# A second expert dispatch whose scatters are reordered and whose last batches are routed in halves

## The edit

Units are now eleven: five batches of 8 tiles, and the last three batches as six halves of 4 tiles, of which each ends with a step. In a unit all second choices are scattered first, then all first choices. The first choices of a unit wait until the second choices of the unit before have landed (two semaphores in turn, seconds0 and seconds1); nothing else waits for landings up to the end, but for the one scatter at which half of the tiles is through. Scatters are dealt out from one list: in each step up to 2 ahead of the pow, and behind it as many as make up to 10 in the step.

VectorE's choice for a unit comes in the step behind the one that ends it (odd steps too, now), its slots one step later. xn is signalled in halves of a step, and the ranks of the last unit stand ahead of the last attention matmuls. TensorE waits for wg1 only ahead of the first logits. VectorE makes bo_r before kf, and waits for rows_stored before it. half_dispatched is now one increment by GpSimd.

```diff
-        units = [(b * TB, TB) for b in range(NB - 1)] + [((NB - 1) * TB, TB // 2), ((NB - 1) * TB + TB // 2, TB // 2)]
+        whole = NB - 3
+        units = [(b * TB, TB) for b in range(whole)] + [(h * TB // 2, TB // 2) for h in range(2 * whole, 2 * NB)]
+        NU = len(units)
+        due = [(u, k, t0 + m) for u, (t0, nt) in enumerate(units) for k in (1, 0) for m in range(nt)]
+        def ending(step):
+            return [u for u, (t0, nt) in enumerate(units) if (t0 + nt) // 4 - 1 == step]
+        def placed(u, turn):
+            return sum(nt for t0, nt in units[turn:u + 1:2])
...
-                        sp.wait_ge(sem("half_dispatched"), 16 * NT)
+                        sp.wait_ge(sem("half_dispatched"), 1)
...
-            def put1(u, first, last):
...
-                if first == 0 and u:
-                    late = t0 > NT // 2
-                    pool.wait_ge(sem("dispatched1" if late else "half_dispatched"), 16 * 2 * (t0 - late * (NT // 2)))
...
+            def put1(first, last):
+                for s_ in range(first, last):
+                    u, k, i = due[s_]
+                    t0, nt = units[u]
+                    if k == 1 and i == t0:
+                        pool.wait_ge(sem("slot1"), u + 1)
+                        pool.wait_ge(sem("n1"), (t0 + nt) // 2)
+                    if k == 0 and i == t0 and u:
+                        pool.wait_ge(sem(f"seconds{(u - 1) % 2}"), 16 * placed(u - 1, (u - 1) % 2))
+                    if k == 0 and i == t0 == NT // 2:
+                        pool.wait_ge(sem("firsts1"), 16 * i)
+                        pool.sem_inc(sem("half_dispatched"), 1)
+                    nc.gpsimd.indirect_dma_start(disp, bass.IndirectOffsetOnAxis(ap=slot1[:, i, k:k + 1], axis=0),
+                                                 xn[:, i, :], None).then_inc(sem(f"seconds{u % 2}" if k else "firsts1"), 16)
+            out = ready = 0
             for n in range(2 * NB):
-                if n % 2:
-                    put1((n - 5) // 2, 12, 16)
-                    if n == 2 * NB - 1:
-                        put1((n - 3) // 2, 0, 2)
-                    pows(n)
-                    put1((n - 3) // 2, 2 if n == 2 * NB - 1 else 0, 4)
-                else:
-                    put1((n - 4) // 2, 4, 8)
-                    pows(n)
-                    put1((n - 4) // 2, 8, 12)
-            put1(NB - 2, 4, 16)
-            put1(NB - 1, 0, TB)
-            put1(NB, 0, TB)
+                ready += sum(2 * units[u][1] for u in ending(n - 2))
+                early = min(ready, out + 2)
+                put1(out, early)
+                pows(n)
+                out = min(ready, early + 8)
+                put1(early, out)
+            put1(out, 2 * NT)
...
-            pe.wait_ge(sem("wg1_in"), 16)
             pe.wait_ge(sem("ey"), Q0)
             end_xT(0)
...
-            dve.wait_ge(sem("consts1"), 9)
             dve.wait_ge(sem("ey"), Q0)
-            y.mark(v.tensor_scalar(kf[:, 0, :], ff[:, 0, :], -1.0, float(E * CAP), ALU.mult, ALU.add))
...
+            dve.wait_ge(sem("rows_stored"), 2)
             dve.wait_ge(sem("shared_in"), 64)
...
             for n in range(2 * NB):
...
-                if n % 2 and b >= 0:
-                    end_slots(b)
+                for u in ending(n - 2):
+                    end_slots(u)
...
                 shift(n)
+                for u in ending(n - 1):
+                    end_choose(u)
                 if n == 2 * NB - 1:
-                    end_choose(NB - 1)
-                    end_slots(NB - 1)
+                    end_slots(NU - 2)
                 if n % 2 and b >= 0:
                     end_attention(b)
-                if n % 2 == 0 and n:
-                    end_choose(n // 2 - 1)
```

More of the change, by code:

```diff
@@ L469, in _ @@
                     store(b)
-                sp.wait_ge(sem("dispatched1"), 16 * NT)
+                sp.wait_ge(sem("firsts1"), 16 * NT)
+                for turn in range(2):
+                    sp.wait_ge(sem(f"seconds{turn}"), 16 * placed(NU - 1, turn))
                 def rows(n, r, first):
@@ L652, in _ @@
             pool.wait_ge(sem("att_add"), NB)
-            pool.wait_ge(sem("dispatched1"), 16 * NT)
+            pool.wait_ge(sem("firsts1"), 16 * NT)
+            for turn in range(2):
+                pool.wait_ge(sem(f"seconds{turn}"), 16 * placed(NU - 1, turn))
             nc.gpsimd.memset(fp[:, :, :, :].rearrange("p a b d -> p (a b d)"), 0.0).then_inc(sem("fp_zero"), 1)
@@ L845, in end_norm @@
                     last = nc.scalar.activation(xn[:, n * 4 + a, 0:D], yb[:, n * 4 + a, :], ACT.Identity, bias=enb[:, a:a + 1], scale=erstd[:, a:a + 1])
-                last.then_inc(sem("n1"), 1)
+                    if a % 2:
+                        last.then_inc(sem("n1"), 1)
             def end_xT(n):
@@ L1286, in end_rows @@
             def end_rows(n, j):
-                pe.wait_ge(sem("n1"), n + 1)
+                pe.wait_ge(sem("n1"), 2 * n + j + 1)
                 if n or j:
@@ L1298, in end_logits @@
                     pe.wait_ge(sem("lg1"), n)
[L1299 to L1303, removed]
+                else:
+                    pe.wait_ge(sem("wg1_in"), 16)
+                for u in ending(n - 1):
+                    pe.wait_ge(sem("rk_read"), u + 1)
                 for k in range(DK):
@@ L1353, in _ @@
                     end_xT(n + 1)
-                if n % 2 and b >= 0:
-                    end_ranks(b)
+                for u in ending(n - 2):
+                    end_ranks(u)
                 if n:
@@ L1372, in _ @@
             end_rows(n, 0)
-            end_ranks(NB - 1)
+            end_ranks(NU - 2)
             end_rows(n, 1)
@@ L1377, in _ @@
             end_val(NB - 1)
+            end_ranks(NU - 1)
             end_att(NB - 1)
-            end_ranks(NB)
             def turn2(n, r, w):
@@ L1930, in _ @@
             dve.sem_inc(sem("bo_r"), 1)
+            dve.wait_ge(sem("consts1"), 9)
+            y.mark(v.tensor_scalar(kf[:, 0, :], ff[:, 0, :], -1.0, float(E * CAP), ALU.mult, ALU.add))
+            y.mark(v.tensor_scalar(kf[:, 1, :], ff[:, 1, :], -1.0, float(E * CAP + CAP - 1), ALU.mult, ALU.add))
             for n in range(2 * NB):
@@ L1941, in _ @@
                 shift(n)
+                for u in ending(n - 1):
+                    end_choose(u)
                 if n == 2 * NB - 1:
-                    end_choose(NB - 1)
-                    end_slots(NB - 1)
+                    end_slots(NU - 2)
                 if n % 2 and b >= 0:
                     end_attention(b)
-                if n % 2 == 0 and n:
-                    end_choose(n // 2 - 1)
             end_tokens(NB - 1)
-            end_choose(NB)
-            end_slots(NB)
+            end_choose(NU - 1)
+            end_slots(NU - 1)
             tq3 = tq1[:, :].rearrange("p (e t) -> p e t", e=E)
```

3 lines of the change are left out of this document (1 added, 2 removed).

## What the kernel has to compute

```
xn = layernorm(x)
x = x + attention(xn) + experts(xn)

# attention: softmax over an axis of length 1, so every token of a batch gets the
# same row, out of the sum of xn over the batch
# experts: E = 8, two choices for each token, room for 2048 rows per expert
logits = xn @ wg ; scores = softmax(logits) ; topv, topi = top_k(scores, 2)
locs = cumsum over (all first choices, then all second choices) of one_hot(topi)
pos = place of the choice in its expert ; valid = pos < capacity
disp[topi, pos] += xn            # the dispatch
y = relu(disp @ w1 + b1) @ w2 + b2
out = sum over the two choices of gate * y[topi, pos]
```

## The kernel as it stood

| what | value |
|---|---|
| median of 3 runs (lowest, highest) | 1623.18 us (1620.67, 1623.5) |
| the profiled execution, and its span | 1621.93 us, 1620.3 us |
| TensorE busy over the span | 1498.4 us (92%) |
| GpSimd busy over the span | 833.6 us (51%) |
| VectorE busy over the span | 1002.9 us (62%) |
| scatters of the second dispatch (L585) | 128, 135.0 us |
| pows of the end stage (L571) | 16, 16.5 us |

### Profiler output for the unedited kernel

How to read it: one execution, slowest core, us unless ns; L and a number is a source line. 1 busy time by engine, 2 the same in 40 slices (tenths; PEclk the granted TensorE clock), 3 DMA queues, 4 the chain that set the end, 5 groups by cost and what they waited for, 6 DMA issues and landing times.

```text
span 1620.3 us, 35206 instructions
## 1 busy us (share of the span) xinstructions
PE 1498.4 (92%) x11615; PEld 1282.4 (79%) x11617; DVE 1002.9 (62%) x2484; ACT 646.4 (40%) x1489; POOL 833.6 (51%) x782
## 2 busy tenths in 40 slices
PE   7788899999999799999529999999999999999996
PEld 6687888788888576667319899899988989989995
DVE  5674022377776467777715867758675775866663
ACT  4855012366666466666402232322322332232231
POOL 2127776366666206656653644445563554546432
PEclk8999579999999899999759999999999999999998
DMA  6304579777776336769333223132322223223210
GB/s 165 106 31 142 174 205 280 211 236 234 237 234 231 137 107 209 232 205 279 112 127 96 82 76 116 60 94 75 110 83 62 89 75 110 84 99 105 66 45 35
DMA packets 164481, 221.06 MB, mean 136 GB/s; under 512 B 30052, under 2 KB 126380, under 8 KB 164352
## 3 DMA queue, kind: packets, MB, share of 16 engines
q1 hardware_dynamic: 124560, 118.62, 25.1%
q0 software_dynamic: 35680, 100.41, 17.7%
q10 hardware_dynamic: 4112, 0.26, 0.2%
HBM read 133.14 MB, written 87.84 MB: 136 GB/s over the span
## 4 chain that ended last, share of the span: by engine, by line
PE 57%; POOL 3%; issue 2%; DVE 2%; DMA 1%; ACT 1%; DVEq 0%; POOLq 0%; ACTq 0%
PE bank L1412 23%; PE bank L1399 22%; PE bank L1263 3%; POOL dispatched L585 3%; PE bank L1278 2%; PE bank L1387 2%; PE bank L1283 1%; PE bank L1243 1%; DMA dispatched<-xn,slot 1%; PE bank L1292 1%; PE bank L1306 0%; ACT nT L874 0%; PE bank L1275 0%; PE bank L1328 0%; PE bank L1334 0%
## 5 line engine op out<-in xcount | busy, mean ns | idle before, releaser
L959 ACT ACTIVATE hf<-bank,b1c 128x512 f32<-128x512 f32 x256 | 176.3, 689 | 540.1 <-PE bank L1399 453.2
L1412 PE MATMUL bank<-w2h,hTh 128*128 128x256 f32 x1024 | 292.3, 285 | 0.0
L1412 PE MATMUL bank<-w2h,hTl 128*128 128x256 f32 x1024 | 289.7, 283 | 0.0
L1412 PE MATMUL bank<-w2l,hTh 128*128 128x256 f32 x1024 | 289.7, 283 | 0.0
L648 POOL DMA_INDIRECT out_dram<-fp,idxu x128 | 132.3, 1033 | 220.0 <-DVEq L2013 177.8
L1997 DVE TENSOR_TENSOR hTl<-hf,hTh 128x512 fp32r<-128x512 f32 x256 | 237.7, 928 | 8.8
L640 POOL DMA_INDIRECT fp<-out_dram,idxu x128 | 136.0, 1063 | 171.4 <-DVEq L1987 91.7
L1399 PE MATMUL bank<-fTh,w1h 128*128 128x512 f32 x512 | 205.5, 401 | 7.5 <-issue 4.8
L1399 PE MATMUL bank<-fTl,w1h 128*128 128x512 f32 x512 | 202.8, 396 | 0.0
L1399 PE MATMUL bank<-fTh,w1l 128*128 128x512 f32 x512 | 202.2, 395 | 0.0
L1412 PEld LDWEIGHTS bank<-w2l,hTh 128*128 128x128 f32 x1024 | 196.5, 192 | 0.0
(11 more groups left out here) (309 smaller groups left out, 2720.6 us busy)
## 6 DMA issues: line engine op xcount, KB each, us to landing
er<-dispatched SPq DMA_DIRECT2D x34, 518.0 KB, 4.1
fr<-dispatched SPq DMA_DIRECT2D x32, 518.0 KB, 3.8
th<-conv_kernels SPq DMA_DIRECT2D x32, 512.0 KB
yl<-expert_rows SPq DMA_DIRECT2D x16, 1024.0 KB, 7.3
wr<-in_L_ffn_w_dram POOLq DMA_DIRECT2D x14, 1024.0 KB, 5.8
xr<-in_L_attn_x_dram SPq DMA_DIRECT2D x16, 512.0 KB
x_and_norm<-xr SPq DMA_DIRECT2D x16, 512.0 KB, 2.7
xg<-x_and_norm SPq DMA_DIRECT2D x16, 512.0 KB, 3.9
```

The source lines that it names most:

```text
L959: nc.scalar.activation(hf[:, j % 2, :], bank[2 + j % 2][:, :], ACT.Relu, bias=b1c[:, ds(e, 1), j]).then_inc(sem("hf"), 1)
L1412: last = nc.tensor.matmul(o, x, y[r][:, j, :], start=(j == 0 and i == 0 and a % 2 == 0), stop=(j == HK - 1 and i == 2), skip_group_check=True)
```

## On the chip

New time over old: 0.9931, so faster.

The changed kernel takes 1610.69 us (median of 6 runs, 1608.36 to 1615.59) where the kernel before takes 1622.81 beside it (6 runs, 1618.82 to 1623.5). The ratio is 0.9931, 95% interval 0.9915 to 0.9947: faster by 0.69%, 11.2 us of 1622.8. The forecast was 1608.5, range 1603 to 1616.

A forecast was written before the change was run, and what follows sets the result against it. The end of the scatter stage was taken as the bound, with TensorE standing still 37.5 us before the expert blocks. Terms -10.0 + 3.3 + 5.6 - 13.6 = -14.7 us gave 1608.5, own range 1605 to 1612 (1603 to 1616 with three rivals).

The forecast's parts named there:

- Start, -10.0: Scatter stage's start: TensorE no longer waits for gate weights before its transposes, output matmuls begin earlier; 10.0 us won.
- the clock falls: Rival at the stage's start: TensorE's clock drops despite the shorter gaps; 3.1 us worse, 1611.6; 13 in 100.
- Even steps, +3.3: Steps 4, 6, 8, 10: two more scatters make the pow late, 0.8 us each reaches TensorE; 3.3 us lost.
- all 8.5 us of the delay are lost: Rival for steps 4 to 10: the late pow costs its whole delay, no slack absorbs it; 1613.7; 12 in 100.
- Steps 11 to 15, +5.6: Late steps: extra choices and slot computations make VectorE the chain, 76.1 us instead of 70.45; 5.6 us lost.
- Tail, -13.6: Behind step 15's pow: 22 scatters instead of 30, no landing waits, four scatters held 1.0 us each; 13.6 us won.
- scatters are not held beside VectorE: Rival for the tail: large VectorE instructions don't delay scatters, so 4.0 us aren't paid; 1604.5; 8 in 100.
- The moved weight loads: First expert's weight loads, signalled at 737.3 in step 11, delay step 14's load; covered by 4 us, no cost.
- Slower: Rival: scatters land slowly beside the weight loads in steps 11 to 14, 22.8 us more, 1631.3; 5 in 100.
- start wins nothing: Rival at the stage's start: the rows_stored wait or an unseen one replaces the old; 1618.5; 4 in 100.

The follow-up runs named there:

- e1: Kernel before with only the new start (late gate-weight wait, bias rows before scatter constants): 1614.95 us, ratio 0.9950.
- e4: Changed kernel with first choices scattered ahead of second choices inside each unit: 1626.37 us, ratio 1.0007.
- e9: Changed kernel; no scatters before even-step pows up to 10, attention sum before choice (steps 11, 13), last two sums' row from PSUM, weight differences after last landing: 1599.76 us.
- e5: Changed kernel with no scatter issued ahead of the pow in even steps up to 10: 1606.75 us, ratio 0.9899.
- e7: Changed kernel with the first expert's two weight differences made only after all scatters have landed: 1607.67 us, ratio 0.9890.
- e6: Changed kernel with the last two attention sums reading their row from PSUM instead of ScalarE's SBUF copy: 1609.30 us, ratio 0.9909.
- e2: Changed kernel with the old start put back: 1620.69 us, ratio 0.9989 against the kernel before.
- e8: Changed kernel with VectorE's attention sum ahead of the choice in steps 11 and 13: 1611.82 us, ratio 0.9916.
- e10: Changed kernel unaltered, run once more: 1611.25 us, ratio 0.9930.

## Review

### Why the prediction was right

- **Start, -10.0: right, -9.8.** It is 50.4 us to hT of step 3 in seven of the ten profiles with the new start; in the three others (e1, e4, e9) the rival "the clock falls" came about, at 51.5. It was priced at 3.1 and costs 1.2, because the first transposes are still at full clock (e1's windows). The argument against it, that the gaps are short, didn't hold: the clock fell behind 1.35 us. (By its own rows the forecast's 10.1 is 10.2; it went on with 10.0.)
- **Even steps, +3.3: right, +3.6** in the changed kernel's profile, and +4.4 in the six profiles in which the clock fell in step 7. e5 takes all of it away. The mechanism is the forecast's: a pow some 2 us late, of which the choice's wait for logits takes 1.3; so the rival that all 8.5 us of the delay are lost falls. What the forecast didn't have is that the delay opens a wait on TensorE in which the clock can fall.
- **Steps 11 to 15, +5.6: right where TensorE's clock holds** (75.6 to 75.8 against 70.5, +5.1 to 5.4). In the changed kernel's profile and e7's the clock fell to 0.50 in step 13, and it is +6.9. No step of the forecast had that. TensorE waited 0.7, 1.8, 0.5 and 1.8 us for hT in steps 12 to 15, where 1 to 3 was forecast.
- **Tail, -13.6: mis-sized by 0.9.** The four held scatters cost 1.93 + 1.37 + 0.94 + 0.94 = 5.2 us over their 0.96, not 4.0; the landing took 1.6, not 1.8. That they are held, and by what, is shown by e6, e7 and e9; the rival that scatters are not held beside VectorE falls. That no landing is waited for is shown against e4.
- **The moved weight loads: mis-timed, at no cost.** The signal was put at 737.3 by the old times, 9.8 us behind the pow of step 11. SP's rows have the first load 0.04 us behind the start of that pow, at 721.00:

```profile
...
721.04 0.37 SPq L476 DMA_DIRECT2D w_raw<-in_L_ffn_w_dram  x1
...
722.18 4.14 SPq L478 DMA_DIRECT2D b1c<-in_L_ffn_b_dram  x1
736.52 2.06 SPq L469 DMA_DIRECT2D xg<-x_and_norm  x1
...
```

  So GpSimd gives the increment while the six scatters that stand between that pow and it in the program are still to come (they run from 722.25 to 730.75); the landings that make it safe are waited for ahead of it in the program. The load of step 14 sits 2.06 us in issue instead of 5.84, and no step waits for it.
- **Slower**, by landings beside the weight loads: nothing of it in the changed kernel, whose scatters idle 0.3 us in all on a landing. The rival "start wins nothing" falls by e1.

The sum by the profiled executions is -0.2 - 9.8 + 3.6 + 6.9 - 12.7 + 2.8 = -9.4 us (spans 1620.3 and 1610.8); by the medians it is 12.1, by the ratio 11.2. The forecast's 14.7 was 2.6 to 3.5 us too good: 0.9 in the tail, 0.3 to 1.1 in the even steps (1.1 where the clock fell in step 7), up to 1.3 in steps 11 to 15 where the clock fell, 0.2 at the start. That is 1.4 to 3.5, and 1.2 more in an execution whose clock falls at the start; no single step carries it.

### What to carry to other kernels

Where an engine's chain of small transfers ends a stage, count what stands beside each of them: here a large VectorE instruction with two SBUF operands held GpSimd's scatter to 0.8 us past its own end, and the cure was to read one operand from PSUM or to move it behind the chain. Order transfers that must wait for each other so that others stand between them: the same 128 scatters with the same waits in the other order cost all of the gain (e4). And when one engine is handed work ahead of a short instruction that another engine waits for, put it behind that instruction if there is idle time there (e5).

### What the runs showed of the hardware

- TensorE's clock fell in short gaps, and not always the same. With an idle time of 1.83 to 1.86 us for hT in step 13 it fell to 0.50 in four profiles (the changed kernel's, e4, e7, e9) and stayed at 1.00 in five (e2, e5, e6, e8, e10). With 1.34 to 1.36 us in step 7 it fell in six of eight, and with 1.35 us at the start in three of ten (e1, e4, e9). What decides isn't settled.
- The same code ahead of the change ended between 534.3 and 543.8 us in these profiles, and the expert blocks behind it took 783.3 to 788.8, the longest where the clock in the stretch from 200 to 215 us behind the load of fr was 0.77 to 0.89 instead of 1.00 (five profiles, 785.1 to 788.8; the others 783.3 to 784.7). e8's, by windows:

```profile
...
1025.53:1040.53 15.00, 12.23 (x41) 9.70 (x42) 7.40 (x14) 4.11 (x7) 8.23 (x8) 0.77 0.16 54
...
```

  The six times of the changed kernel spread by 7.2 us and the nine of e10 by 12.2, more than most of these edits are worth.
